# Applying every layer norm on GpSimd instead of VectorE in a macaron transformer block

**Profiler page.** How to read it: one execution, slowest core, us unless ns; L and a number is a source line. 1 busy time by engine, 2 the same in 40 slices (tenths; PEclk the granted TensorE clock), 3 DMA queues, 4 the chain that set the end, 5 groups by cost and what they waited for, 6 DMA issues and landing times.

```text
span 517.4 us, 8252 instructions
## 1 busy us (share of the span) xinstructions
PE 469.8 (91%) x2680; PEld 247.1 (48%) x2680; DVE 414.0 (80%) x1283; ACT 304.5 (59%) x641; POOL 180.8 (35%) x183
## 2 busy tenths in 40 slices
PE   0699889879896899999999999999998999999995
PEld 0367656646562333333333333333343776777773
DVE  4869858877868989999999998999855778697853
ACT  1545436445352677767777776877767544445443
POOL 6465434434452312111120203030321334444553
PEclk9999989999997899999999999999999999999999
DMA  8850000400612251303020200000000000001000
GB/s 252 177 115 1 1 2 0 94 14 9 160 32 61 63 152 33 96 1 94 1 93 4 72 25 3 1 2 3 2 1 1 1 1 1 0 2 42 1 21 20
DMA packets 18031, 21.38 MB, mean 41 GB/s; under 512 B 2692, under 2 KB 15428, under 8 KB 17988
## 3 DMA queue, kind: packets, MB, share of 16 engines
q1 hardware_dynamic: 17988, 20.86, 15.8%
HBM read 12.79 MB, written 4.19 MB: 33 GB/s over the span
## 4 chain that ended last, share of the span: by engine, by line
PE 61%; DVE 12%; ACT 3%; issue 2%; POOL 1%; POOLq 0%; DVEq 0%; ACTq 0%
PE ps L892 13%; PE ps L879 12%; PE ps L860 11%; PE ps L700 4%; PE ps L701 4%; PE ps L702 4%; DVE m L1186 2%; DVE ps L1190 2%; PE ps L760 2%; PE ps L744 2%; PE ps L758 2%; PE ps L757 2%; DVE pr L1102 2%; ACT pr L679 1%; DVE xn L1030 1%
## 5 line engine op out<-in xcount | busy, mean ns | idle before, releaser
L679 ACT ACTIVATE pr<-ps 128x512 f32<-128x512 f32 (+3 forms) x384 | 159.4, 496 | 55.5 <-PE ps L879 55.3
L440 POOL TENSOR_TENSOR hl<-pr,hh 128x512 fp32r<-128x512 f32 x80 | 103.1, 1291 | 110.7 <-ACT hh L531 110.5
L1190 DVE CUSTOM_DVE_ANT_0 ps<-ps,mask 128x128 f32<-128x128 f32 (+3 forms) x256 | 121.5, 500 | 6.1 <-PE ps L860 5.0
L860 PE MATMUL ps<-Ks,Qs 128*128 128x512 bf16 (+3 forms) x384 | 117.1, 334 | 8.6 <-DVE m L1186 3.9
L879 PE MATMUL ps<-Qs,Ks 128*128 128x512 bf16 (+3 forms) x384 | 114.6, 332 | 0.8
L480 POOL TENSOR_SCALAR_AFFINE_SELECT pr<-pr 128x512 f32<-128x512 f32 x64 | 42.0, 656 | 180.2 <-ACT pr L679 180.2
L1186 DVE TENSOR_REDUCE m<-ps 128x1 f32<-128x512 f32 x128 | 87.6, 684 | 14.9 <-PE ps L860 14.9
L1093 DVE TENSOR_TENSOR pr<-ps,pr 128x512 f32<-128x512 f32 x80 | 55.1, 689 | 49.3 <-ACT pr L504 43.6
L504 ACT ACTIVATE pr<-ps 128x512 f32<-128x512 f32 x80 | 47.8, 598 | 74.8 <-PE ps L702 73.6
L892 PE MATMUL ps<-pr,Vs 128*9 128x512 f32 (+3 forms) x768 | 79.9, 488 | 2.4 <-ACT pr L679 1.8
L879 PEld LDWEIGHTS ps<-Qs,Ks 128*128 128x128 bf16 x384 | 35.7, 98 | 82.9 <-ACT pr L679 68.4
(11 more groups left out here) (125 smaller groups left out, 589.4 us busy)
## 6 DMA issues: line engine op xcount, KB each, us to landing
Qs<-parts SPq DMA_DIRECT2D x16, 288.0 KB
Ks<-parts SPq DMA_DIRECT2D x48, 96.0 KB
parts<-oT SPq DMA_DIRECT2D x16, 192.0 KB, 3.3
Qs<-pads SPq DMA_DIRECT2D x1, 1792.0 KB
Ks<-pads SPq DMA_DIRECT2D x1, 1792.0 KB
out_dram<-x SPq DMA_DIRECT2D x4, 256.0 KB, 2.3
x<-in_x SPq DMA_DIRECT2D x1, 768.0 KB, 9.9
oT<-in_w_gate SPq DMA_DIRECT2D x1, 640.0 KB, 4.7
```

Source lines behind the costliest of these rows:

```text
L440: pool.tensor_tensor(hl[:, g % 2, :], hid_h[:, g % 2, :], hh[:, g % 2, :].bitcast(F32), ALU.subtract)\
L679: act.activation(pr[:, U % NPB, h, 0:w], ps[:, st_bank(i), 0:w], ACT.Exp).then_inc(exp_done, 1)
L860: pe.matmul(ps[:, bank, 0:w], Qs[:, n, half, h, i * P:(i + 1) * P], Ks[:, n, piece, h, 0:w], start=True, stop=True).then_inc(a_psum, 1)
L1190: dve.tensor_tensor_reduce(out=ps[:, bank, 0:w], in0=ps[:, bank, 0:w], in1=mask[:, CH - w:CH], scale=1.0, scalar=-3e38, op0=ALU.add, op1=A ...
```

**Starting point.**

| | before |
|---|---|
| median of three runs | 520.65 us (519.34 to 520.72) |
| the profiled execution's own time | 519.11 us |
| its span in the trace | 517.4 us |
| TensorE (PE) busy | 469.8 us, 91% |
| VectorE (DVE) busy | 414.0 us, 80% |
| ScalarE (ACT) busy | 304.5 us, 59% |
| GpSimd (POOL) busy | 180.8 us, 35% |
| mean granted TensorE clock | 0.987 |
| VectorE writing normalised slices (line 1030), 48 times | 24.57 us |

**Task.**

```
def layernorm(x, eps=1e-05):
    m = mean(x); v = var(x)                      # over the last axis
    return (x - m) / sqrt(v + eps)

x = x + 0.5 * ffn(layernorm(x))      # 16 experts of 64, top 2, and a shared one of 256
x = x + attention(layernorm(x))      # 16 heads of 8, causal
x = x + 0.5 * ffn(layernorm(x))      # the same weights again
```

**Change tried.** The four slices of every norm are written by GpSimd, behind the power that gives the inverse deviation, with the mean and that inverse deviation as per-row scalars. VectorE keeps the statistics. In the first feed-forward, VectorE takes the statistics of block c+2 at the end of block c, where it took those of block c+1 at the start of block c. The attention norm on GpSimd moves behind the low part of its piece. The statistics wait until the preceding norm in the same buffer has been applied.

```diff
@@ GpSimd
-            def inv_sqrt(k, ready, done, n):
-                pool.wait_ge(ready, n + 1)
+            def normalise_x(k, c, ready, done, turned, xn_ready):
+                pool.wait_ge(ready, c + 1)
                 pool.tensor_tensor(rstd[:, k, :], ve[:, k, :], neg_half[:], ALU.pow).then_inc(done, 1)
+                pool.wait_ge(done, c + 1)
+                ge(pool, turned, c)
+                for t in range(TC):
+                    ins = pool.tensor_scalar(xn[:, k, t, :], x[:, c * TC + t, :], mv[:, k, t, 0:1], rstd[:, k, t:t + 1],
+                                             ALU.subtract, ALU.mult)
+                ins.then_inc(xn_ready, 1)
 
             def front(s, c):
-                inv_sqrt(0, s["ve_ready"], s["pow_done"], c)
+                normalise_x(0, c, s["ve_ready"], s["pow_done"], s["xT_psum"], s["xn_ready"])
 
             def side(c):
-                inv_sqrt(1, ve2_ready, pow2_done, c)
+                normalise_x(1, c, ve2_ready, pow2_done, xTa_psum, xn2_ready)
@@ GpSimd, first feed-forward
                 for f in range(NF):
+                    low_h(s, c * NF + f - 2)
                     if c and f == 5:
                         side(c - 1)
-                    low_h(s, c * NF + f - 2)
                     if f == 0 and c + 1 < NCH:
                         front(s, c + 1)
@@ VectorE
-            def statistics(k, c, ready):
-
+            def statistics(k, c, ready, normalised):
+
+                ge(dve, normalised, c)
                 for t in range(TC):
                     ins = dve.bn_stats(st[:, k, t, :], x[:, c * TC + t, :])
...
-            def normalise_x(k, c, done, xn_ready):
-
-                dve.wait_ge(done, c + 1)
-                for t in range(TC):
-                    ins = dve.tensor_scalar(xn[:, k, t, :], x[:, c * TC + t, :], mv[:, k, t, 0:1], rstd[:, k, t:t + 1],
-                                            ALU.subtract, ALU.mult)
-                ins.then_inc(xn_ready, 1)
@@ VectorE, run of a feed-forward
-                            if f == 0 and c + 1 < NCH and not stats_ahead:
-                                self.stats(c + 1)
-                            if f == (0 if stats_ahead else 1) and c + 1 < NCH:
-                                self.norm(c + 1)
-                            if f == 9 and c + 2 < NCH and stats_ahead:
+                            if f == 9 and c + 2 < NCH:
                                 self.stats(c + 2)
@@ VectorE, beside the first feed-forward
                     if f == 4:
                         first.add_y(c - 1)
                         stats_a(c - 1)
-                    if f == 6:
-                        norm_a(c - 1)
@@ VectorE, order of the whole
             first.stats(0)
-            first.norm(0)
...
             dve.wait_ge(attn_w_loaded, 8 * 16)
+            first.stats(1)
             first.run(early, side0)
...
-                if k == EARLY + 8:
-                    norm_a(NCH - 1)
...
             second.stats(0)
-            normalise(1, 0, PROJ_BANKS[0])
-            second.norm(0)
-            for i in range(1, TC):
+            for i in range(TC):
                 normalise(1, i, PROJ_BANKS[i % 3])
```

More of the change, by code:

```diff
@@ L1038, in stats @@
                 def stats(self, c):
[L1039 to L1043, removed]
+                    statistics(0, c, self.s["ve_ready"], self.s["xn_ready"])
                 def low_xT(self, c, bank=FRONT_BANK):
@@ L1107, in add_y, with run @@
                         .then_inc(self.s["y_added"], 1)
-                def run(self, early, after, stats_ahead=False):
+                def run(self, early, after):
                     for c in range(NCH):
@@ L1138, in stats_a @@
                 dve.wait_ge(first.s["y_added"], k + 1)
[L1139 to L1143, removed]
+                statistics(1, k, ve2_ready, xn2_ready)
             def rest(k):
@@ L1275, in _ @@
             second.stats(1)
-            second.run(lambda c, f, half: None, side1, stats_ahead=True)
+            second.run(lambda c, f, half: None, side1)
             second.add_y(NCH - 1)
```

**Forecast.** The prediction took the limit to be TensorE waiting for normalised rows in the first feed-forward. Gains of 2.5 + 4.5 + 2.5 + 1 less 1.5 made 9 us, giving 511.6 us, between 506 and 519.

**Effect.** New time over old: 1.032, so slower.

The changed kernel takes 535.64 us (532.6 to 539.63, 4 runs) beside 520.0 us for the kernel before on the same chip (518.81 to 520.72, 4 runs): a ratio of 1.032, 95% interval 1.0284 to 1.0356. It is slower by about 15.6 us. The profiled execution has a span of 532.5 us, against 517.4 us.

The account below looks back on a forecast made before the run.

Parts of the forecast that it names:

- A slice on GpSimd takes 0.4 us: Each norm slice on GpSimd, with its scalars, was put at 0.4 us, so 1.6 us for a norm's four slices.
- There is room on GpSimd, 1.3 of some 2.6 us per piece, and the hold-up costs 1.5 us in all: GpSimd: each norm delays the next low part by 1.6 us more, but idle room limits the charge to 1.5 us.
- The second feed-forward has TensorE full and gives nothing: Second feed-forward: TensorE is already full there, so the change was counted as no gain.
- The start gains 2.5 us: Kernel start: TensorE turns the first slices some 3 us sooner, later constants take part back; 2.5 us gained.
- The attention norm comes 1.5 us sooner, three times: First feed-forward: GpSimd's slices end near 104.6 us, no longer behind VectorE's expert routing; 1.5 us saved three times, 4.5 us.
- Of the block norms' own waits of 3.3 us, 2.5 us go away: First feed-forward: TensorE waited 3.3 us for the next block's norm, whose statistics come long before; 2.5 us gained.
- VectorE is relieved of one norm behind the first feed-forward, 1 us: Behind the first feed-forward: VectorE has one norm less to apply, counted as 1 us gained.
- The strongest way to the other side: Rival: 1.0 us slices; no start gain, low parts cost about 12 us, turns 2.4; near 533 us; slower had chance 0.13.
- the sum: Whole kernel: the forecast's gains less its charge, 2.5 + 4.5 + 2.5 + 1 - 1.5 = 9 us faster.

**Why the prediction was wrong.**

The prediction was 511.6 us, 506 to 519, faster; the kernel took 535.64 us and is slower by 3.2%. The main cause: each block norm holds GpSimd for about 4.3 us, one power of 1.0 us and four slices of 0.80 us, ahead of low parts of the hidden product that TensorE needs within one piece. (A block is 512 rows and is worked in ten pieces; a low part is the remainder of the hidden product that GpSimd computes for the down projection.) TensorE's wait for low parts rose from 1.6 to 12.6 us, nearly all of it in four stalls of 2.3 to 3.1 us, and in the second feed-forward of the profiled execution a stretch at the lower granted clock followed each of its two long stalls. With the block norms alone put back on VectorE the kernel took 519.85 us, the time of the kernel before (ratio 1.0006, 0.9984 to 1.0028).

The steps, one by one:

- *A slice on GpSimd takes 0.4 us.* This is the term that failed first. It takes 0.798 us, and all 48 lie between 792 and 802 ns. The forecast took it from an affine select on a tile of the same size, 0.29 us, which has neither per-row scalars nor two arithmetic steps. That row was the nearest by shape, not by kind. The size decided the sign: with only two slices of each norm written, so that a norm took 1.0 + 1.6 us as forecast, the kernel took 513.51 us, ratio 0.9877 to the kernel before. The GPSIMD Engine Reference of the Trainium skill (section Engine selection) calls one-input elementwise work on GpSimd roughly line-rate. For this instruction on 128 columns this case's traces don't agree: 798 ns against a median of 341 ns for the same slice on VectorE. No run separates a fixed part from a rate in it.
- *There is room on GpSimd, 1.3 of some 2.6 us per piece, and the hold-up costs 1.5 us in all.* Wrong in kind as well as in size, and not through the slices alone: with only two slices of each norm written, the norm at its forecast length, TensorE still waited 6.0 us for low parts, 4.4 us more than before. An average share doesn't say when the engine is needed: a run of 4.3 us is longer than a piece, so one or two low parts come late whatever the average. In the second feed-forward the norm even stood ahead of the low part that was due next, which the forecast left out; changing that order alone gave 527.99 us. Splitting each block norm over three pieces, behind the low part in the first of them, gave 528.19 us at the same GpSimd load of 221 us.
- *The second feed-forward has TensorE full and gives nothing.* It lost 8.5 us of the 15.1 us by which the span grew. A full TensorE has nothing to gain there, but every stall in it is lost time. Even with two slices of each norm written it took 2.1 us more than before.
- *The low clock.* No term of the forecast had it. After the stall at 439.3 to 442.3 us TensorE ran at 1.2 GHz for some 3.3 us, which costs half of that; blocks 1 and 2 of the second feed-forward grew by 3.8 and 4.8 us, with stalls of 3.0 and 3.1 us. With the order changed, the clock stayed up and both blocks came back to within 1.3 us of before. The fall doesn't come every time: with the attention norms alone back on VectorE a stall of 2.64 us at the same place was followed by full clock, and that block grew by 1.9 us instead of 3.8 us. Over the whole span the mean granted clock was 0.976 in the profiled execution, against 0.987 before; that is an estimate of 12 us more at the lower level and so of at most 6 us of the 15.1 us. The stalls are the larger part.
- *The start gains 2.5 us.* TensorE could turn the first slices at 9.60 instead of 11.09 us, but the first copy of routing weights came 1.1 us later than before. The constants were put back by more than the norm's length: the last cast began at 20.02 instead of 14.25 us, with affine selects of 2.42 and 1.64 us that had taken 1.16 and 0.40 us, beside VectorE's subtractions. That moved GpSimd's work onto other parts of VectorE's routing. Before, one operation of four columns stood for 2.30 us beside GpSimd's long subtraction; after, three small ones stood for 0.96, 0.98 and 2.80 us (last section), and each takes 0.17 us or so where it is free. TensorE waited 3.0 us for what came of it. With the slices at half their time the copy came at 24.1 us, 0.4 us ahead of before.
- *The attention norm comes 1.5 us sooner, three times.* It came no sooner: TensorE waited 8.0 us in all, before it 7.3 us. The mechanism was right, since with half the slices this wait fell to 2.3 us; the 3.1 us of slices ate it. On either engine these four norms cost the same: the kernel with them alone on GpSimd took 519.85 us, the one with none on it 520.23 us.
- *Of the block norms' own waits of 3.3 us, 2.5 us go away.* They shrank to 0.6 us in the first feed-forward, but the low parts became late in their place. The earlier statistics alone, with all slices on VectorE, gave no gain either (520.23 us, ratio 1.0009): there VectorE's next product became late once, by 1.9 us, and the granted clock was lower in one stretch.
- *VectorE is relieved of one norm behind the first feed-forward, 1 us.* That place lost time: TensorE waited 2.34 us for the last attention norm instead of 0.76 us, and 1.67 us to turn the first block norm of the second feed-forward instead of 0.46 us.
- *The strongest way to the other side* was a slice of 1.0 us, priced at 533 us. Its direction is what happened, with 0.8 us for a slice, but that its price lies near the measured time is partly luck. Its own terms, 12 and 2.4 us on 520.65 us, add up to 535.0 us and not to 533 us, and it spread the loss evenly over twelve norms. In the runs the four attention norms cost nothing that can be measured, four of the eight block norms made the long stalls, and the clock, which it didn't have, took a part. It had been given too little weight: no row showed this instruction on GpSimd, and the sign of the sum turned on it.

What stays open: in the first feed-forward the difference between runs is partly one of granted clock. The stretch from block 0 to block 3 took 98.9 us in the changed kernel and 97.4 us in the one that differs from it only in the second feed-forward, so terms under some 1.5 us there are not resolved. Nor is the rest of the loss told apart. With the low part ahead of the norm in the second feed-forward too, the span was still 6.9 us above the kernel before: 1.2 us at the start, 0.6 us up to the copy of block 3, 3.9 us from there to the first copy of the second feed-forward, and 1.2 us in the last stretch between copies. The 3.9 us hold the later last attention norm (1.6 us) and the later first block norm (1.2 us); the granted clock was lower there too.

**What to carry to other kernels.**

Before work is moved to an engine that the profile calls idle, find the longest time that this engine may be away from the work others wait for, here less than one piece, whose down projections follow each other after 2.3 us at the shortest, and compare it with the longest run that is added, not with the idle share. Where the sum turns on the price of one instruction that no row shows on that engine, work out the price at which the sign changes (here it lies between 0.4 and 0.8 us for a slice) and let it set the chances. If such work must go there, put it behind what is due next and split it, and keep an eye on where the deadline of its last part lies: the spread norm won 6.8 us at the low parts and the clock behind them, and lost a part of what was to be won at its last slice, for which TensorE waited up to 2.9 us.

**What the runs showed of the hardware.**

GpSimd and VectorE can hold each other up, and a small operation then takes as long as the large one beside it. A copy of 128x4 on VectorE took 2.80 us beside GpSimd's subtraction of 2.89 us, and ended with it. The timeline of the kernel after:

```profile
20.30 2.89 POOL L439 TENSOR_TENSOR wdl<-oT,wdh 128x1280 fp32r<-128x1280 f32 x1
...
20.41 2.80 DVE L1072 COPY cf<-rw 128x4 f32<-128x4 f32 x1
```

The kernel before had the same with another operation, which took 0.17 us where it was free (104.81 us):

```profile
16.99 2.92 POOL L433 TENSOR_TENSOR wdl<-oT,wdh 128x1280 fp32r<-128x1280 f32 x1 [1.32 <-ACT wdh L637]
...
17.63 2.30 DVE L1059 TENSOR_TENSOR dz<-mx 128x4 f32<-128x4 f32 x1
```

The other way round GpSimd's selects grew beside VectorE's subtractions of two SBUF tiles, in the timeline of the kernel after. The select below had taken 1.16 us and the subtraction 1.57 us in the kernel before:

```profile
12.62 2.42 POOL L432 TENSOR_SCALAR_AFFINE_SELECT sel<-sel 51x1024 bf16<-51x1024 bf16 x1
...
13.93 2.45 DVE L1213 TENSOR_TENSOR wul<-oT,wuh 128x1280 fp32r<-128x1280 f32 x1
```

The Trainium skill's page SBUF — State Buffer (section Who interferes with whom) says that the two engines share a pair of ports which one instruction holds to its end, for VectorE's copies in their fast modes and for its operations with two SBUF inputs against GpSimd's reads. By that rule the small operation has to stand until GpSimd's instruction ends, and the traces agree: the copy ended at 23.21 us and GpSimd's instruction at 23.19 us, and before the change the operation with two inputs ended at 19.93 us and GpSimd's at 19.91 us. Whether the copy ran in a fast mode no trace shows. VectorE's products with one input in PSUM kept their 0.69 us beside the slices on GpSimd.

The granted clock fell to the lower level after TensorE had stood still for 2.97 us at 439.3 us, and had stayed up at the stalls of 0.65 and 1.08 us at the same places with the order changed. It also stayed up behind a longer one: with the attention norms alone back on VectorE, TensorE stood still for 2.64 us up to 444.52 us, and the windows view (same columns as above) has the clock at 1.00 behind it. So the length of the stall alone doesn't tell whether the clock falls.

```profile
444.50:447.50 3.00, 2.98 (x14) 2.27 (x15) 2.60 (x7) 1.23 (x3) 1.77 (x2) 1.00 0.02 5
```
